# A four-layer image network on one core: the batch loop turned, convolutions without their zero borders, one group less of lead in layer 3

## The chip, the cores and the metric

The kernel runs on one core of a Trainium2 chip. A core has five engines that follow their own instruction streams and wait for each other by semaphores: TensorE (PE in the profile; its weight loads are PEld), VectorE (DVE), ScalarE (ACT), GpSimd (POOL) and SyncE (SP, which here issues the transfers). The metric is the device time of one execution in microseconds; lower is better.

## The reference

The input `x` has 8 images of 128 channels and 64 x 64 pixels, in fp32. Four layers follow each other:

```python
# layer 0: attention over the 4096 pixels
theta, phi, g = W_theta @ x, W_phi @ x, W_g @ x          # 64 x 4096 each
attn = softmax(theta.T @ phi, axis=-1)                   # 4096 x 4096
x = x + w_last @ (attn applied to g)
# layer 1: 3x3 convolution with dilation 3, padding 3, 128 -> 64 channels, batchnorm, gelu, fft2
F2 = fft2(gelu(batchnorm(conv2d(x, conv_w, padding=3, dilation=3))))
x = x + concatenate([abs(ifft2(channel_attention(F2))), abs(ifft2(gate(F2.real) * F2))])
# layer 2: 3x3 convolution, 64x64 -> 66x66, 128 channels; 2x up, leaky relu, 2x down, 12-tap filters
x = down(leaky_relu(up(conv2d(x, w, padding=2) + b_conv) ))
# layer 3: linear attention over tokens with layer norms on keys and values, then a two-product MLP
m  = x @ (qkv attention folded into one 128 x 128 matrix)
out = gelu(o2 @ gelu(o1 @ m) + x)
```

## The kernel before

One batch (image) is worked at a time in a loop over the 8 batches, which every engine runs for itself (`Fori(0, B)`: one copy of the code, with a branch back at its end). The order of work on each engine is written out by hand; there is no scheduler. Where a result of full precision is wanted, a value is kept as a high and a low part (names ending in H and L) and multiplied in two or three products.

**Projections** (`prep`, lines 312 to 339 for TensorE). A batch's columns are cut into `NB` = 8 blocks of 512 pixels. For block k TensorE makes the products theta (line 317, bank 0 or 1), phi (line 324, bank 2 or 5) and g (line 334, four small ones, bank 6 or 7). ScalarE copies each result out as its high part, VectorE subtracts for the low part (lines 1020, 1025, 1027). From block 1 on, four products of the preceding block (`maxpass`, line 346) go between them, and VectorE takes the row maxima of the scores from these (`maximum`, line 1036); the last four stand behind block 7. Then TensorE runs six matmuls whose result isn't used (`keep_warm`, line 309), the maxima are turned into a row (line 353), and the attention's scores begin (line 359).

**Attention** is a loop over 8 blocks, followed by **layer 1**: `conv1` computes 8 groups of 8 rows; for each of the 9 taps and the two parts of the padded image one matmul of 8 x 64 = 512 columns adds into one bank (line 441). **Layer 2**: `conv2` computes 11 groups of 6 rows of 66 pixels, 9 taps times three products, 396 columns each (line 548), with transposes and the resampling of the last column strip between them. `resample` then goes over the channels in pairs, in an inner loop of 31 turns (`Fori(0, NGR // 2 - 1)`): up along rows (lines 620 to 622), up along columns (630 to 632), down along columns (640).

**Layer 3** (`keys_values`): `down_rows(p)`, p = 0 to 7, makes block p of the layer's input by 32 small products (line 671); ScalarE copies the even ones out of their bank, VectorE the odd ones. `tokens(q)`, q = 0 to 15, makes keys and values of 256 pixels (line 681), and `product(q - 3)` their sums (line 689). `down_rows` stands two blocks ahead of the tokens that read it.

**The MLP** (`mlp`) closes the batch: for each block k a first product (line 737, bank 0 or 1), a gelu on ScalarE into `uu` (line 991), a second product (line 730, bank 6 or 7), the addition of `X` on VectorE into `tt` (line 1310), a second gelu into `oo`. SP waits for that, sends the block out, and then loads the next batch's block of `X`. Only then do the branch and the next batch's projections come. The core of it is:

```python
for k in range(NB):
    ...
    pe.matmul(bank[k % 2][:, :], GTm[:, :], X[:, k * BW:(k + 1) * BW], start=True, stop=True).then_inc(u_ready, 1)
    if k >= 1:
        second(k - 1)
second(NB - 1)
```

GpSimd, at the head of a batch, fills constant rows of two tiles as soon as the first addition of the MLP is done, copies phi's blocks (line 1411), and after the fourth of them sets the borders of layer 1's padded image to zero.

Of the kernel before, what the change touches and what calls it, by code (L numbers as in the profile page):

```python
# [5 lines left out]
B, C, H, W = 8, 128, 64, 64  # L6
# [46 lines left out]
START = 4  # L53
# [14 lines left out]
def past_round(e, third):  # L68
    g = 3 * (e - PAST_AT) + third
    return g if 0 <= g < NRG + 2 else None  # L70

# [7 lines left out]
def build(nc, T, out):  # L79
# [3 lines left out]
    with ctx:  # L83
# [19 lines left out]
        eps5, eps6 = sb("eps5", [128, 1]), sb("eps6", [128, 1])  # L103
# [101 lines left out]
        psT = (bank[2], bank[3], bank[6], bank[7])  # L205
        psS, psA, psYH, psYL, psZ = bank[0:NS], bank[3:5], bank[5], bank[6], bank[7]
# [48 lines left out]
        def _(sp):  # L255
# [49 lines left out]
        def _(pe):  # L305
# [5 lines left out]
            def prep(b):  # L311
                for k in range(NB):
                    xk = X[:, k * BW:(k + 1) * BW]
                    pe.wait_ge(x_in[k], (b + 1) * 16)
                    if k >= 2:
                        pe.wait_ge(thL_done, b * NB + (k - 1))
                    pe.matmul(bank[k % 2][:, :], wth2[:, :], xk, start=True, stop=True).then_inc(th_ready, 1)
                    if k >= 1:
                        pe.wait_ge(phL_done, b * NB + k)
                        maxpass(b * NB, 0, 4 * k - 4)  # L320
                        maxpass(b * NB, 0, 4 * k - 3)
                    if k >= 2:
                        pe.wait_ge(phL_done, b * NB + (k - 1))
                    pe.matmul(bank[(2, 5)[k % 2]][:, :], wph2[:, :], xk, start=True, stop=True).then_inc(ph_ready, 1)
                    if k >= 1:
                        maxpass(b * NB, 0, 4 * k - 2)
                        maxpass(b * NB, 0, 4 * k - 1)
                    if k >= 2:
                        pe.wait_ge(g_done, b * NB + (k - 1))
                    else:  # L330

                        pe.wait_ge(t_done, b * NB + START)
                    for s in range(4):
                        last = pe.matmul(bank[6 + k % 2][:, s * CB:(s + 1) * CB], X[:, k * BW + s * 128:k * BW + (s + 1) * 128],
                                         wg[:, :], start=True, stop=True)
                    last.then_inc(g_ready, 1)
                pe.wait_ge(phL_done, (b + 1) * NB)
                for s in range(MC - 4, MC):
                    maxpass(b * NB, 0, s)
# [85 lines left out]
            def conv1(b):  # L425
                for r in range(NB):
# [111 lines left out]
            def conv2(b):  # L538
                for e, r in enumerate(CONV_ORDER):
# [4 lines left out]
                    n = 0  # L544
                    for t in range(TAPS):
                        ky, kx = divmod(t, 3)
                        for wt, part in ((w3H, PH2), (w3H, PL2), (w3L, PH2)):
                            last = pe.matmul(bank[e % 2][:, 0:CROWS * HC], wt[:, t, :], part[:, CROWS * r + ky:CROWS * r + ky + CROWS, kx:kx + HC],  # L548
# [125 lines left out]
            def keys_values(b):  # L674
# [50 lines left out]
            def mlp(b):  # L725
                def second(k):
                    pe.wait_ge(u_done, b * NB + (k + 1))
                    if k >= 2:
                        pe.wait_ge(t_done, b * NB + (k - 1) + START)
                    pe.matmul(bank[6 + k % 2][:, :], o2t[:, :], uu[:, k % 2, :], start=True, stop=True).then_inc(o2_ready, 1)  # L730

                keep_warm(bank[2], 2)
                pe.wait_ge(gt_done, b + 1)
                for k in range(NB):
                    if k >= 2:
                        pe.wait_ge(u_done, b * NB + (k - 1))
                    pe.matmul(bank[k % 2][:, :], GTm[:, :], X[:, k * BW:(k + 1) * BW], start=True, stop=True).then_inc(u_ready, 1)
                    if k >= 1:
                        second(k - 1)
                second(NB - 1)  # L740

            def layers(b):
# [8 lines left out]
                mlp(b)  # L751
# [4 lines left out]
            with pe.Fori(0, B) as b:  # L756
                prep(b)
                pe.wait_ge(g_done, (b + 1) * NB)
                pe.wait_ge(thL_done, (b + 1) * NB)
                plain(pe)  # L760
                keep_warm(bank[0], 6)
# [3 lines left out]
                pe.wait_ge(thL_done, (b + 1) * NB)  # L765
# [9 lines left out]


        @block.scalar
        def _(act):
            def prep(b):
                for k in range(NB):  # L780
                    ck = slice(k * BW, (k + 1) * BW)
                    act.wait_ge(th_ready, b * NB + (k + 1))
                    act.activation(ThH[:, ck], bank[k % 2][:, :], ACT.Copy).then_inc(thH_done, 1)
                    act.wait_ge(ph_ready, b * NB + (k + 1))
                    act.activation(PhS[:, ck], bank[(2, 5)[k % 2]][:, :], ACT.Copy).then_inc(phH_done, 1)
                    act.wait_ge(g_ready, b * NB + (k + 1))
                    act.activation(gA[:, 4 * k:4 * k + 4, 1:CB + 1], bank[6 + k % 2][:, 0:4 * CB].rearrange("p (s k) -> p s k", s=4), ACT.Copy).then_inc(gh_done, 1)
# [172 lines left out]
            def layer3(b):  # L960
# [9 lines left out]
                for q in range(NG3):  # L970
                    if q % 4 == 0 and q // 2 + 2 < 8:
                        resampled(q // 2 + 2)
# [8 lines left out]
                def final(k):  # L981
                    act.wait_ge(t_done, b * NB + (k + 1) + START)

                    act.wait_ge(out_sem[k % 2], (b * (NB // 2) + k // 2) * 16 + START)
                    act.activation(oo[:, k % 2, :], tt[:, k % 2, :], ACT.Gelu).then_inc(o_done, 1)

                for k in range(NB):
                    act.wait_ge(u_ready, b * NB + (k + 1))
                    if k >= 2:
                        act.wait_ge(o2_ready, b * NB + (k - 1))  # L990
# [543 lines left out]
```

## Time and profile before

| | |
|---|---|
| median of 3 runs | 6123.86 us (6123.35 to 6129.22) |
| the profiled execution | 6127.32 us, its span 6125.5 us |
| TensorE busy | 5833.5 us, 95% of the span, 37264 instructions |
| VectorE, ScalarE, GpSimd busy | 70%, 61%, 50% |
| granted clock of TensorE, mean | 0.989 |
| chain that ended last | TensorE 84%, VectorE 6%, ScalarE 5%, "issue" 4% |

The span is one execution from its first instruction to its last, eight batches after one another, about 763 us from one MLP to the next. "Busy" counts the time in which at least one instruction of an engine runs; a wait is named by what ended it, and "issue" is time in which an engine waited for nothing that the profile shows.

### The profile page before, as it was taken

What the parts mean: (1) busy time and instruction counts of PE and PEld (TensorE: products, weight loads), DVE (VectorE), ACT (ScalarE), POOL (GpSimd) and SP (SyncE); (2) the same over time, 40 slices, a digit from 0 to 9 for tenths busy, and PEclk for the clock granted to TensorE, in tenths of its full rate; (3) what the DMA queues carried; (4) which work ended last, traced back from release to release, by engine and by line L of the source; (5) the groups of instructions that cost most, each with busy time, mean ns of one, the idle gap of its engine ahead of it and who ended that gap; (6) DMA issues with size and microseconds to landing.
All of it is one profiled execution on the core that took longest, in us unless ns stands there. A gap on an engine that the chain in (4) does not pass through costs nothing.

```text
span 6125.5 us, 126943 instructions
## 1 busy us (share of the span) xinstructions
PE 5833.5 (95%) x37264; PEld 4557.7 (74%) x37264; DVE 4295.2 (70%) x8278; ACT 3738.0 (61%) x7171; POOL 3032.9 (50%) x3196
## 2 busy tenths in 40 slices
PE   7999999999999999999999999999999999999999
PEld 5768867788577886778867788677886778867788
DVE  7963689646896468964689646895468954689546
ACT  5874468744686446864468644686446864368644
POOL 5870358702587025870258612686126861268612
PEclk9999999999999999999999999999999999999999
DMA  1000000000000000000000000000000000000000
GB/s 29 1 1 1 1 29 1 1 1 1 29 1 1 1 1 29 1 1 1 4 25 1 1 1 12 17 1 1 1 17 13 1 1 1 23 7 1 1 1 14
DMA packets 22943, 42.51 MB, mean 7 GB/s; under 512 B 4004, under 2 KB 5742, under 8 KB 22382
## 3 DMA queue, kind: packets, MB, share of 16 engines
q1 hardware_dynamic: 22382, 35.76, 1.8%
q8 instruction: 262, 4.29, 0.3%
q14 instruction: 299, 2.45, 0.1%
HBM read 18.98 MB, written 16.78 MB: 6 GB/s over the span
## 4 chain that ended last, share of the span: by engine, by line
PE 84%; DVE 6%; ACT 5%; issue 4%; DMA 1%; SPq 0%; DVEq 0%; POOL 0%; POOLq 0%; ACTq 0%
PE bank L346 8%; PE bank L359 8%; PE bank L548 7%; PE bank L360 7%; PE bank L419 7%; PE bank L389 7%; PE bank L441 5%; PE bank L640 4%; PE bank L671 4%; PE bank L620 2%; DVE mx L1036 2%; PE bank L630 2%; PE bank L461 1%; PE bank L516 1%; PE bank L453 1%
## 5 line engine op out<-in xcount | busy, mean ns | idle before, releaser
L1074 DVE TENSOR_TENSOR PL<-bank,PH 128x512 fp32r<-128x512 f32 x2048 | 1392.2, 683 | 102.4 <-ACT PH L820 100.7
L1036 DVE TENSOR_REDUCE mx<-bank 128x1 f32<-128x512 f32 x2048 | 1384.7, 682 | 94.8 <-PE bank L346 93.7
L820 ACT ACTIVATE PH<-bank 128x512 fp32r<-128x512 f32 x2048 | 1225.5, 598 | 145.5 <-ACT bank L810 19.3
L810 ACT ACTIVATE bank<-bank 128x512 f32<-128x512 f32 x2048 | 1206.3, 589 | 152.7 <-PE bank L360 150.2
L1393 POOL TENSOR_TENSOR sumA<-sumA,PH 128x512 f32<-128x512 f32 x896 | 1175.2, 1312 | 116.8 <-ACT PH L820 112.4
L1393 POOL TENSOR_TENSOR sumB<-sumB,PH 128x512 f32<-128x512 f32 x768 | 996.8, 1298 | 33.0 <-ACT PH L820 32.8
L346 PE MATMUL bank<-PhS,ThH 128*128 128x512 f32 x2048 | 836.5, 415 | 54.3 <-DVE PhS L1025 30.3
L359 PE MATMUL bank<-ThH,PhS 128*128 128x512 f32 x2048 | 838.3, 409 | 38.6 <-DVE PL L1074 36.1
L419 PE MATMUL bank<-PH,gA 128*128 128x512 f32 x2048 | 816.8, 399 | 1.3 <-ACT YH L803 1.3
L389 PE MATMUL bank<-PL,gA 128*65 128x512 f32 x2048 | 813.6, 397 | 1.3 <-DVE PL L1074 0.9
L360 PE MATMUL bank<-ThL,PhA 66*128 66x512 f32 x2048 | 814.5, 398 | 0.0
L346 PEld LDWEIGHTS bank<-PhS,ThH 128*128 128x128 f32 x2048 | 389.7, 191 | 358.9 <-issue 229.3
L1451 POOL CAST XgH<-XhH 66x132 fp32r x512 | 209.0, 408 | 879.3 <-DVE XhL L1192 538.1
L359 PEld LDWEIGHTS bank<-ThH,PhS 128*128 128x128 f32 x2048 | 385.2, 188 | 241.8 <-DVE PL L1074 149.3
L419 PEld LDWEIGHTS bank<-PH,gA 128*128 128x128 f32 x2048 | 387.3, 189 | 107.2 <-issue 16.2
L360 PEld LDWEIGHTS bank<-ThL,PhA 66*128 66x128 f32 x2048 | 386.8, 189 | 60.6
L941 ACT ACTIVATE S1H<-bank 66x276 fp32r<-66x276 f32 x512 | 203.6, 398 | 295.9 <-PE bank L622 295.9
L389 PEld LDWEIGHTS bank<-PL,gA 128*65 128x65 f32 x2048 | 282.7, 138 | 100.1 <-DVE PL L1074 6.0
L640 PE MATMUL bank<-dnw_sb,Yt 128*69 128x64 f32 x4096 | 348.2, 228 | 5.8 <-DVE Yt L1238 5.8
L1439 POOL MEMSET XrH<- 64x1280 f32 x8 | 9.3, 1166 | 668.8 <-DVE X_sb L1167 668.8
L1402 POOL MEMSET PhA<- 2x4096 f32 x8 | 28.0, 3505 | 611.4 <-DVE tt L1310 609.8
L640 PEld LDWEIGHTS bank<-dnw_sb,Yt 128*69 128x69 f32 x4096 | 313.0, 143 | 18.9 <-DVE Yt L1238 8.1
(246 smaller groups left out, 11602.9 us busy)
## 6 DMA issues: line engine op xcount, KB each, us to landing
X_sb<-x SPq DMA_DIRECT2D x64, 256.0 KB, 3.8
out<-oo SPq DMA_DIRECT2D x64, 256.0 KB, 2.8
w<-w SPq DMA_DIRECT2D x1, 576.0 KB
w<-w SPq DMA_DIRECT2D x1, 288.0 KB
wkv<-wkv SPq DMA_DIRECT2D x1, 128.0 KB
dnm_sb<-dnm SPq DMA_DIRECT2D x1, 69.0 KB
wlastH_sb<-wlastH SPq DMA_DIRECT2D x1, 65.0 KB
ident_sb<-ident SPq DMA_DIRECT2D x1, 64.0 KB
```

Of the source, the lines that this page charges most:

```text
L346: pe.matmul(psA[s % 2][:, :], ThH[:, j * BW + t * 128:j * BW + (t + 1) * 128], PhS[:, k * BW:(k + 1) * BW], start=True, stop=True).then_in ...
L359: pe.matmul(psS[T % NS][:, :], PhS[:, i * 128:(i + 1) * 128], ThH[:, blk], start=True, stop=False)
L360: pe.matmul(psS[T % NS][:, :], PhA[:, i * 128:(i + 1) * 128], ThL[:, blk], start=False, stop=True).then_inc(s_ready, 1)
L389: pe.matmul(psYL[0:CB + 1, :], gA[:, i, 0:CB + 1], PL[:, T % NPL, :], start=i == 0, stop=i == MC - 1).then_inc(pvL_done, 1)
L419: pe.matmul(psYH[:, :], gA[:, i, 1:2 * CB + 1], PH[:, T % NPH, :], start=i == 0, stop=i == MC - 1).then_inc(pvH_done, 1)
L548: last = pe.matmul(bank[e % 2][:, 0:CROWS * HC], wt[:, t, :], part[:, CROWS * r + ky:CROWS * r + ky + CROWS, kx:kx + HC], start=n == 0, st ...
L640: last = pe.matmul(bank[6 + s][0:HK, (c * 2 + h) * W:(c * 2 + h + 1) * W], Yt[:, s, c * HU + h * HK:c * HU + (h + 1) * HK], dnw[:, :], sta ...
L810: act.activation(psS[T % NS][:, :], psS[T % NS][:, :], ACT.Exp).then_inc(exp_done, 1)
L820: act.activation(PH[:, T % NPH, :], psS[T % NS][:, :], ACT.Copy).then_inc(ph_done, 1)
L1036: v.reduce_max(mx8[:, j % 2, t, k:k + 1], psA[s % 2][:, :], AX.X).then_inc(a_used, 1)
L1074: v.tensor_tensor(PL[:, T % NPL, :], psS[T % NS][:, :], PH[:, T % NPH, :].bitcast(f32), ALU.subtract).then_inc(pl_done, 1)
L1393: pool.tensor_tensor(to, of, PH[:, T % NPH, :].bitcast(f32), ALU.add).then_inc(sum_step, 1)
```

## The change

It has three parts.

1. **The loop is turned.** The MLP is cut into `first`, `second` (TensorE, VectorE) and `final` (ScalarE). `closing(n)` at a batch's end makes the first products of blocks 0 to 3 and the second products of 0 to 2. `rounds(n, old, new)` makes the projections of batch n and weaves in what is left of the MLP of batch n - 1: in round k `second(k + 3)` up to k = 4 and `first(k + 4)` up to k = 3. The batch loop now runs over 1 to 7; batch 0 stands ahead of it in a copy of its own, and the last MLP's rest stands behind it. The banks are given out anew: theta 0, phi 2, g 5 and the second product 6 have one bank each where they had two, the first product has 1 and 7. VectorE's four maxima of a round stand two before the theta subtraction and two after g's. SP loads a block of `X` before it sends the output. GpSimd sets the borders to zero before the last of its eight copies instead of after the fourth. ScalarE runs one small Gelu at the head of `closing` and one small Exp at the head of a batch, whose result isn't used. Four `keep_warm` matmuls stand before the row products instead of six. Some semaphores count in steps of 3 or 5, and start at 40 instead of 4.
2. **Convolutions without zero borders.** In `conv1` and `conv2` a matmul leaves out the columns and rows that only meet the zero border: with the outer taps 62 of 64 columns, or 64 of 66, and fewer rows in the first and last row groups. `conv1` takes the middle tap first, and `conv2` turns the order of the tap rows in group 0, so that the first matmul of each group covers the whole bank.
3. **Layer 3**: `down_rows` one block ahead instead of two, with ScalarE's and VectorE's copies moved accordingly.

```diff
+def inside(at, n, tap, pad):
+    return slice(max(0, pad - tap - at), min(n, pad + H - tap - at))
+def even(s):
+    return slice(s.start // 2 * 2, (s.stop + 1) // 2 * 2)
...
+        psTh, psPh, psG, psU, psO = bank[0], bank[2], bank[5], (bank[1], bank[7]), bank[6]
...
+                    if more:
+                        sp.wait_ge(t_done, b * (MLP * NB) + (MLP * (k + 1) + START))
+                        sp.dma_start(X[:, ck], x_v[b + 1, :, ck]).then_inc(x_in[k], 16)
                     sp.wait_ge(o_done, b * NB + (k + 1) + START)
                     sp.dma_start(out_v[b, :, ck], oo[:, k % 2, :]).then_inc(out_sem[k % 2], 16)
-                    if more:
-                        sp.wait_ge(t_done, b * NB + (k + 1) + START)
-                        sp.dma_start(X[:, ck], x_v[b + 1, :, ck]).then_inc(x_in[k], 16)
...
+            def second(n, back, k):
+                pe.wait_ge(u_done, n * (MLP * NB) + MLP * (k + 1 - back * NB))
+                if k >= 1:
+                    pe.wait_ge(t_done, n * (MLP * NB) + (MLP * (k - back * NB) + START))
+                pe.matmul(psO[:, :], o2t[:, :], uu[:, k % 2, :], start=True, stop=True).then_inc(o2_ready, 1)
...
+                for k in range(NB):
+                    if new:
+                        theta(k)
+                    if old and k + 3 < NB:
+                        second(n, 1, k + 3)
+                    if new and k >= 1:
+                        pe.wait_ge(phL_done, n * (LOW * NB) + LOW * k)
+                        maxpass(n * NB, 0, 4 * k - 4)
+                        maxpass(n * NB, 0, 4 * k - 3)
+                    if new:
+                        phi(k)
+                    if old and k + 4 < NB:
+                        first(n, 1, k + 4)
+                    if new:
+                        gee(k)
+                    if new and k >= 1:
+                        maxpass(n * NB, 0, 4 * k - 2)
+                        maxpass(n * NB, 0, 4 * k - 1)
...
-                    for t in range(TAPS):
+                    to = bank[r % 2][:, :].rearrange("p (y x) -> p y x", x=W)
+                    for t in (4, 0, 1, 2, 3, 5, 6, 7, 8):
                         ky, kx = divmod(t, 3)
+                        y, x = inside(8 * r, 8, DIL * ky, DIL), even(inside(0, W, DIL * kx, DIL))
                         for part in (PH1, PL1):
-                            last = pe.matmul(bank[r % 2][:, :], w1s[:, t, :], part[:, 8 * r + DIL * ky:8 * r + DIL * ky + 8, DIL * kx:DIL * kx + W],
+                            last = pe.matmul(to[:, y, x], w1s[:, t, :], part[:, shifted(y, 8 * r + DIL * ky), shifted(x, DIL * kx)],
...
+                        if r == 0:
+                            ky = 2 - ky
                         for wt, part in ((w3H, PH2), (w3H, PL2), (w3L, PH2)):
+                            y, x = inside(CROWS * r, CROWS, ky, 2), even(inside(0, HC, kx, 2))
+                            if n == 0:
+                                y, x = slice(0, CROWS), slice(0, HC)
...
                 down_rows(b, 0)
-                down_rows(b, 1)
                 for q in range(NG3 + 3):
-                    if q % 2 == 0 and q // 2 + 2 < 8:
-                        down_rows(b, q // 2 + 2)
+                    if q % 2 == 0 and q // 2 + 1 < 8:
+                        down_rows(b, q // 2 + 1)
...
-                keep_warm(bank[0], 6)
+                keep_warm(bank[0], 4)
...
+            rounds(0, False, True)
+            batch(0)
+            closing(0)
+            plain(pe)
+            with pe.Fori(1, B) as n:
+                rounds(n, True, True)
+                batch(n)
+                closing(n)
+                plain(pe)
+            rounds(B, True, False)
...
-                    if k == 3:
+                    if k == NB - 1:
                         for q in range(2):
                             pool.wait_ge(out_sem[q], b * (NB // 2) * 16 + START)
                         plain(pool)
                         zeros((PH1, PL1), DIL, zero1)
```

The order of TensorE's instructions at the end of a batch, before (lines 737 and 730 are the MLP's products, 756 is the loop's branch):

```order
L730 MATMUL bank<-uu,o2t_sb 128x512
L737 MATMUL bank<-X_sb,GTm_sb 128x512
L730 MATMUL bank<-uu,o2t_sb 128x512
L737 MATMUL bank<-X_sb,GTm_sb 128x512
L730 MATMUL bank<-uu,o2t_sb 128x512 x2
L756 REGISTER_ALU
L756 COMPARE_AND_BRANCH
```

The same work after the change, round 1 of the projections, behind the branch (line 352 is theta, 334 the MLP's second product, 395 `maxpass`, 357 phi, 328 the MLP's first product, 363 g; ISA and REGISTER_ALU rows prepare waits):

```order
L352 MATMUL bank<-X_sb,wth_sb 128x512
L331 REGISTER_ALU
L333 REGISTER_ALU
L334 MATMUL bank<-uu,o2t_sb 128x512
L395 MATMUL bank<-PhS,ThH 128x512 x2
L357 MATMUL bank<-X_sb,wph_sb 128x512
L328 MATMUL bank<-X_sb,GTm_sb 128x512
L363 MATMUL bank<-wg_sb,X_sb 128x64 x4
L393 ISA
L395 MATMUL bank<-PhS,ThH 128x512
L393 REGISTER_ALU
L395 MATMUL bank<-PhS,ThH 128x512
```

The MLP's products 3 to 7 have moved across the branch, one or two into each round.

TensorE in layer 2's convolution, before, in the first tap rows of the second group (line 571 is a transpose between them):

```order
L548 MATMUL bank<-PL_79,w3H_sb 128x396
L548 MATMUL bank<-PH_78,w3L_sb 128x396
L566 ISA
L571 MATMUL bank<-ident_sb,Xc 66x128 x3
L548 MATMUL bank<-PH_78,w3H_sb 128x396
L548 MATMUL bank<-PL_79,w3H_sb 128x396
```

After the change, in its first group, the last tap of one tap row and the first two of the next:

```order
L605 MATMUL bank<-PH_78,w3H_sb 128x6x64
L605 MATMUL bank<-PL_79,w3H_sb 128x6x64
L605 MATMUL bank<-PH_78,w3L_sb 128x6x64
L605 MATMUL bank<-PH_78,w3H_sb 128x5x64
L605 MATMUL bank<-PL_79,w3H_sb 128x5x64
L605 MATMUL bank<-PH_78,w3L_sb 128x5x64
L605 MATMUL bank<-PH_78,w3H_sb 128x330
L605 MATMUL bank<-PL_79,w3H_sb 128x330
```

The matmuls have the same count and order of operands, and fewer columns: 6 rows of 64, 5 rows of 64, 5 rows of 66.

TensorE in the first half of a turn of the resampling loop, before:

```order
L627 REGISTER_ALU
L628 REGISTER_ALU
L630 MATMUL bank<-S1H,upH_sb 128x276
L631 MATMUL bank<-S1L,upH_sb 128x276
L632 MATMUL bank<-S1H,upL_sb 128x276
L640 MATMUL bank<-dnw_sb,Yt 69x64 x4
L616 REGISTER_ALU
L620 MATMUL bank<-upH_sb,XgH 66x138
```

After the change:

```order
L684 REGISTER_ALU
L685 REGISTER_ALU
L687 MATMUL bank<-S1H,upH_sb 128x276
L688 MATMUL bank<-S1L,upH_sb 128x276
L689 MATMUL bank<-S1H,upL_sb 128x276
L694 REGISTER_ALU
L697 MATMUL bank<-dnw_sb,Yt 69x64 x4
L673 ISA
L677 MATMUL bank<-upH_sb,XgH 66x138
```

The matmuls are the same; one register instruction has come in ahead of the down products, and one has turned into another kind.

## Rows read from the trace of the kernel before

**Rows 1.** Page, part 1: busy us, share of the span, instructions.

```profile
PE 5833.5 (95%) x37264; PEld 4557.7 (74%) x37264; DVE 4295.2 (70%) x8278; ACT 3738.0 (61%) x7171; POOL 3032.9 (50%) x3196
```

**Rows 2.** Waits of TensorE: what was waited for, total us, times, longest us.

```profile
PE bank L317 <- issue: 23.7, 7, 4.8
```

**Rows 3.** Timeline, batch 4 to 5: start, us, engine, line, idle before.

```profile
4579.81 1.98 PE L737 MATMUL bank<-X_sb,GTm_sb 128*128 128x512 f32 x4
...
4582.59 1.02 PE L737 MATMUL bank<-X_sb,GTm_sb 128*128 128x512 f32 x2
...
4582.79 0.69 DVE L1310 TENSOR_TENSOR tt<-bank,X_sb 128x512 f32<-128x512 f32 x1 [3.03 <-PE bank L730]
...
4583.45 1.02 PE L730 MATMUL bank<-uu,o2t_sb 128*128 128x512 f32 x2
...
4593.98 1.13 PE L730 MATMUL bank<-uu,o2t_sb 128*128 128x512 f32 x2 [0.71 <-ACT uu L991]
...
4599.89 2.07 PE L317 MATMUL bank<-X_sb,wth_sb 128*128 128x512 f32 x2 [4.79 <-issue]
```

**Rows 4.** Stretches: length, busy PE, PEld, DVE, ACT, POOL, clock, DMA, GB/s.

```profile
4600.00:4606.00 6.00, 6.00 (x15) 3.54 (x15) 1.65 (x3) 2.86 (x4) 0.60 (x1) 0.52 0.18 50
4627.75:4632.38 4.63, 4.03 (x19) 2.25 (x18) 4.19 (x8) 1.58 (x3) 0.61 (x1) 1.00 0.00 0
```

**Rows 5.** Timeline of TensorE, one round of projections.

```profile
4629.29 0.71 PE L346 MATMUL bank<-PhS,ThH 128*128 128x512 f32 x2 [0.47 <-DVE PhS L1025]
4629.84 1.02 PE L324 MATMUL bank<-X_sb,wph_sb 128*128 128x512 f32 x2
4630.64 1.07 PE L346 MATMUL bank<-PhS,ThH 128*128 128x512 f32 x2
4631.54 1.00 PE L334 MATMUL bank<-wg_sb,X_sb 128*128 128x64 f32 x8
4632.38 1.08 PE L317 MATMUL bank<-X_sb,wth_sb 128*128 128x512 f32 x2
```

**Rows 6.** Timeline, end of the projections, VectorE and TensorE.

```profile
4640.48 1.39 DVE L1036 TENSOR_REDUCE mx<-bank 128x1 f32<-128x512 f32 x2 [0.25 <-PE bank L346]
...
4640.94 2.64 PE L309 MATMUL bank<-w3H_sb 128*128 128x512 f32 x6
...
4645.31 0.47 PE L359 MATMUL bank<-ThH,PhS 128*128 128x512 f32 x1
```

**Rows 7.** Timeline of TensorE: layer 1's convolution, layer 2's, short matmuls.

```profile
4223.83 0.41 PE L441 MATMUL bank<-PH,w1s_sb 128*128 128x512 f32 x1
4224.07 0.41 PE L441 MATMUL bank<-PL,w1s_sb 128*128 128x512 f32 x1
...
4358.62 0.34 PE L548 MATMUL bank<-PL,w3H_sb 128*128 128x396 f32 x1
...
4359.35 0.35 PE L548 MATMUL bank<-PH,w3L_sb 128*128 128x396 f32 x1
...
4376.09 0.27 PE L593 MATMUL bank<-upL_sb,XrH 128*120 128x138 f32 x1
4376.20 0.27 PE L594 MATMUL bank<-upH_sb,XrL 128*120 128x138 f32 x1
```

**Rows 8.** Chain of work, layer 3: start us, us, what.

```profile
4535.20 3.57 PE bank L671 x32
...
4542.47 3.57 PE bank L671 x32
...
4564.28 0.93 PE bank L681 x4
...
4567.98 0.93 PE bank L681 x4
```

**Rows 9.** Timeline of TensorE, inner loop of the resampling in layer 2.

```profile
4470.22 0.70 PE L640 MATMUL bank<-dnw_sb,Yt 128*69 128x64 f32 x8
4470.89 0.28 PE L620 MATMUL bank<-upH_sb,XgH 128*66 128x138 f32 x1
```

More of the change, by code:

```diff
@@ L52 @@
 SETUP = 12
-START = 4
+START = 40
+LOW, MLP = 3, 5
 def chans(g):
@@ new lines, in first @@
+            def first(n, back, k):
+                if k >= 2:
+                    pe.wait_ge(u_done, n * (MLP * NB) + MLP * (k - 1 - back * NB))
+                pe.matmul(psU[k % 2][:, :], GTm[:, :], X[:, columns(k)], start=True, stop=True).then_inc(u_ready, 1)
+            def second(n, back, k):
[3 more added lines that the diff above has]
+                pe.matmul(psO[:, :], o2t[:, :], uu[:, k % 2, :], start=True, stop=True).then_inc(o2_ready, 1)
@@ new lines, in closing, with rounds, theta, phi @@
+            def closing(n):
+                keep_warm(bank[2], 2)
+                pe.wait_ge(gt_done, n + 1)
+                first(n, 0, 0)
+                first(n, 0, 1)
+                second(n, 0, 0)
+                first(n, 0, 2)
+                second(n, 0, 1)
+                first(n, 0, 3)
+                second(n, 0, 2)
+            def rounds(n, old, new):
+                def theta(k):
+                    pe.wait_ge(x_in[k], n * 16 + 16)
+                    if k >= 1:
+                        pe.wait_ge(thL_done, n * (LOW * NB) + LOW * k)
+                    pe.matmul(psTh[:, :], wth2[:, :], X[:, columns(k)], start=True, stop=True).then_inc(th_ready, 1)
+                def phi(k):
+                    if k >= 1:
+                        pe.wait_ge(phL_done, n * (LOW * NB) + LOW * k)
+                    pe.matmul(psPh[:, :], wph2[:, :], X[:, columns(k)], start=True, stop=True).then_inc(ph_ready, 1)
+                def gee(k):
+                    if k >= 1:
+                        pe.wait_ge(g_done, n * (LOW * NB) + LOW * k)
@@ L342, in maxpass @@
+                if new:
+                    pe.wait_ge(phL_done, n * (LOW * NB) + LOW * NB)
+                    for s in range(MC - 4, MC):
+                        maxpass(n * NB, 0, s)
             def maxpass(g, j, s):
@@ L755, in _, with batch @@
             pe.wait_ge(setup, SETUP)
[L756 to L759, printed above, removed]
+            def batch(b):
+                pe.wait_ge(g_done, b * (LOW * NB) + LOW * NB)
+                pe.wait_ge(thL_done, b * (LOW * NB) + LOW * NB)
+                pe.wait_ge(t_done, b * (MLP * NB) + START)
                 plain(pe)
-                keep_warm(bank[0], 6)
+                keep_warm(bank[0], 4)
                 rows(b * NB)
@@ new lines, in rounds, with theta, phi, gee @@
+            def rounds(n, old, new):
+                def theta(k):
+                    act.wait_ge(th_ready, n * NB + (k + 1))
+                    act.activation(ThH[:, columns(k)], psTh[:, :], ACT.Copy).then_inc(thH_done, 1)
+                def phi(k):
+                    act.wait_ge(ph_ready, n * NB + (k + 1))
+                    act.activation(PhS[:, columns(k)], psPh[:, :], ACT.Copy).then_inc(phH_done, 1)
+                def gee(k):
+                    act.wait_ge(g_ready, n * NB + (k + 1))
+                    act.activation(gA[:, 4 * k:4 * k + 4, 1:CB + 1], psG[:, 0:4 * CB].rearrange("p (s k) -> p s k", s=4), ACT.Copy).then_inc(gh_done, 1)
+                for k in range(NB):
+                    if new:
+                        theta(k)
+                        phi(k)
+                    if old and k + 4 < NB:
+                        first(n, 1, k + 4)
+                    if new:
+                        gee(k)
+                    if old and k + 3 < NB:
+                        final(n, 1, k + 3)
@@ L1362, in _ @@
                 layer3(b)
+            rounds(0, False, True)
+            batch(0)
+            closing(0)
+            with v.Fori(1, B) as n:
+                rounds(n, True, True)
+                batch(n)
+                closing(n)
+            rounds(B, True, False)
         @block.gpsimd
```

177 lines of the change are left out of this document (80 added, 97 removed).

## The prediction

> **What bounds the kernel now.** I read the page first. TensorE is busy for 95% of the span and no other engine for more than 70% [rows 1]; the reader is to see that a microsecond counts only where it leaves TensorE's own stream or one of its few idle places. The waits of TensorE come next: the one that this change works on is "issue" before the theta product, 23.7 us in 7 times, so 3.4 us at each return of the batch loop [rows 2]. The timeline around the return from batch 4 to 5 shows what surrounds it [rows 3]: the multilayer perceptron (MLP) of the old batch begins at 4579.81, its products alternate 0.86 us apart (4582.59 to 4583.45), its last one starts at 4593.98, TensorE then stands idle for 4.79 us, and the next batch's first theta product starts at 4599.89 and takes 2.07 us. That product is slow because the granted clock over the first six microseconds is 0.52, the lower of its two levels (1.2 and 2.4 GHz), after the idle time; in a later round it is 1.00 [rows 4]. The same stretches show the round of projections itself, 4.63 us with TensorE busy for 4.03 and VectorE for 4.19: the two pass work to each other and both are nearly full. Last I read the convolutions, whose matmuls follow each other without a gap [rows 7], layer 3's chain [rows 8] and the resampling loop [rows 9].
>
> **The boundary between two batches, before.** From the MLP's first product at 4579.81 to the first score at 4645.31 it is 65.50 us [rows 3, 6]. The parts: 20.08 to the first theta product; then 41.98 to the end of the last row maximum, 4640.48 + 1.39 = 4641.87; then 3.44 to the score. Inside the 41.98, round 0 (theta, phi and g at full speed 0.86, 0.80 and 0.84, sum 2.50 [rows 3, 5]) takes 2.50 / 0.52 = 4.8; seven rounds take 7 x 4.63 = 32.4; 4.8 are left for the tail.
>
> **The boundary after.** Work on both sides of the loop's turn stays the same in amount; what changes is what stands beside what. (a) The closing part holds four first and three second products. The second products now share one bank, so each waits until VectorE has added the one before: 1.02 + 0.69 [rows 3] and two hand-offs, an estimated 0.34 (one of 0.25, as VectorE waits for TensorE in [rows 6], and a shorter one), 2.05 in all, where the pace was 1.72 (two products 0.86 apart). The earliest second product stands one pace ahead of 4582.59, 1.9 us in, so the third starts at 1.9 + 2 x 2.05 = 6.0. (b) From the last product's start to the first theta product I keep the 5.91 of now (4593.98 to 4599.89), since the loop's return still stands between them: 11.9, against 20.08. (c) Five second and four first products, 9 x 0.86 = 7.7, now go into rounds 0 to 4. Round 0 becomes 0.86 + 0.86 + 0.80 + 0.86 + 0.84 = 4.22 at full speed; if the clock is at 0.52 for the same 6 us these do 3.1 of it, and 1.1 is left: 7.1. In rounds 1 to 3 TensorE's sum is 0.86 + 0.86 + 0.80 + 0.86 + 0.84 and two pairs of row-maximum products at 0.55 (4629.29 to 4629.84), 5.32 [rows 5]; VectorE's is 4.19 + 0.69 = 4.88, so TensorE bounds; of its present idle time of 0.60 I leave a third, 5.5 each. Round 4 has no first product, and VectorE's 4.88 bounds it, 4.9. Rounds 5 to 7 keep 4.63, the tail 4.8. Sum 7.1 + 16.5 + 4.9 + 13.9 + 4.8 = 47.2. (d) Two of the six filling matmuls before the row products go; they run at 0.44 each [rows 6], so 3.44 becomes 2.56 if these set the end there, and stays if VectorE's reductions do; I take the first. Together 11.9 + 47.2 + 2.6 = 61.7, a saving of 3.8 per boundary. Bounds for it: zero or a little below, if the single banks cost 0.9 more in each of four rounds; 8.9, as rival C works out. The return here is longer than the mean 3.4 [rows 2], but it stands on both sides and cancels.
>
> Seven boundaries give -26.6. Batch 0's projections stand alone and lose only two filling matmuls, -0.8. Batch 7's MLP stands alone with the single bank: 8 x (2.05 - 1.72) = +2.7. The next X load is issued ahead of the output on SP's queue; it waits for the addition of its block and nothing that is not already done by then, and the first theta product needs block 0 alone. GpSimd's zeroing moves behind seven of the eight copies, beside rounds of 4.63 or more with GpSimd busy for 0.61 in one [rows 4]. Both at nothing; their cover is the length of the rounds.
>
> **The convolutions.** By the shapes, layer 1's loses per batch 1320 columns in each edge row group and 192 in each of the six others, 3792; layer 2's loses 1950 in each of two edge groups and 204 in each of nine, 5736. Sum 9528. The matmuls follow at 0.24 us for 512 columns and at (4359.35 - 4358.62) / 4 = 0.183 for 396 [rows 7], 0.469 and 0.461 ns per column; the line between the two has 0.50. With 0.468: 4.46 us per batch, -35.7 in all. The matmuls follow each other without a gap, so all of it lies on the path. Bounds: at 0.50, -38; and 0, if weight loads set the pace of the shorter matmuls. Against this zero: 138 columns, with weights as large within a tenth, follow at 0.11 [rows 7], and the smallest trimmed matmul has 256 columns, at which 0.468 gives 0.12.
>
> The Trainium skill ("TensorE: Matmul & The Clock Gate", section "Back-to-back issue gap") gives an isolated matmul N/2.4 + 2.5 ns, and says that streams go faster than that formula. For 512 columns the formula has 216 ns and this stream shows 240, so the trace is above both. By its slope the term would be an estimated -31.8 in place of -35.7.
>
> **Layer 3.** One upfront group of row products goes (3.57), one pair of token steps changes from without such a group to with one: 7.27 (4535.20 to 4542.47) in place of 3.70 (4564.28 to 4567.98) [rows 8]. -3.57 + 7.27 - 3.70 = 0.0. The copy out of a group has a whole pair, over 7 us, until it is read. Bounds -4 and +4 per batch if a copy is late or the first pair starts earlier; nearest to the rows is 0.
>
> **The resampling loop** isn't meant to change, but its sequencer instructions do: one more register step ahead of the down products, and larger counts. The steps are short: the next product follows 0.67 after the down products begin, whose own time is 0.70 [rows 9]. 8 x 31 turns at 0.02 us, estimated: +5. Bounds -5 and +20 (0.08 a turn, a little under the 0.11 of one short matmul [rows 7]).
>
> **Sum.** The profiled execution took 6127.3. 6127.3 - 26.6 - 0.8 + 2.7 - 35.7 + 0 + 5 = 6071.9. The median of the runs is 3.5 below the profiled execution: **6068**.
>
> **Rivals.**
> - C, the turn hides more: with MLP work of both kinds on hand the clock doesn't fall for the projections. Then round 0 costs 4.2 and not 7.1 (-2.9), and rounds 1 to 3 go at VectorE's 4.88 (-1.9, where TensorE's copies overlap better); 0.3 goes from the tail: 8.9 per boundary, 36 more in all, 6033. For it: the fall follows idle time, and there is less of it elsewhere. Against it: the 4.79 idle stays.
> - B, the weave gives nothing: four single banks in place of double ones make TensorE and VectorE wait in turn, 0.9 per round in four. Then 6068 + 26.6 = 6095. For it: both engines are near full in a round [rows 4]. Against: the added 1.72 per round is work with no maximum behind it, so it fills the waits.
> - E, the trimmed matmuls go no faster, held by their weight loads (PEld is busy for 74% [rows 1]): 6068 + 35.7 = 6104. Against it the 0.11 at 138 columns.
> - D, slower: the program of each engine is about twice as long, and the inner loops lie elsewhere in it. The long return costs 3.4 us now [rows 2] and the resampling loop's returns show none [rows 9]. If the new place made each of 31 x 7 inner returns cost as much, +738 us, about 6800; it decides against the gain from 20 such returns on (68 / 3.4). Against it: the loop's body is as short as before.
>
> Beside D stands a rule of the Trainium skill ("Runtime: NRT & Kernel Launch", section "Instruction fetch mechanics"): a taken branch whose target is outside the current two pages of instructions waits for a fetch. The trace agrees for the long return with its 3.4; no row here shows it for a short loop.
>
> **How the numbers follow.** Forecast 0.55 (own range 6045 to 6085: 10 either way for the boundaries, and the resampling loop's bounds), C 0.16, B 0.14, E 0.09, D 0.06. Range 6032 to 6104: it holds all but D and the outer halves of C and E. 0.2%, 12 us, is about what a measurement of this kernel can tell from no change, so faster means below 6112: forecast, C, B and E, 0.94, less 0.04 for B and E coming together or D with few returns, 0.90; that and a hundredth of D make 0.05 for no change; the rest of D is 0.05 for slower.
>
> **What would show it.** In the profile after: theta product to theta product 5.5 in rounds 1 to 3; idle "issue" before the first theta still about 3.4 on average and clock near 0.5 behind it; first closing product to first score near 62; conv matmuls of 62 to 64 columns a row at 0.465 ns per column; layer 3's pairs at 7.27; resampling turn unchanged within 0.1. Wrong if the inner loop shows idle "issue", if the trimmed matmuls stay at 0.24 and 0.18, or if rounds with MLP work take over 6.

## The result

The changed kernel takes 6051.1 us (median of 4 runs, 6047.6 to 6057.1) against 6123.6 before; the ratio is 0.9881, with a 95% interval of 0.9864 to 0.9898. It is faster, as forecast, by 1.2%, and by 72 us where I had 56. The result lies in the range of 6032 to 6104 and in the likeliest case's own of 6045 to 6085, near its lower end. The parts did not come out alike, though: two were undersized, one oversized, and one had the wrong sign.

The page of the profile after, and the wait that answers to [rows 2]:

```profile
span 6047.1 us, 126248 instructions
...
PE 5763.1 (95%) x37248; PEld 4525.3 (75%) x37248; DVE 4292.9 (71%) x8278; ACT 3746.8 (62%) x7187; POOL 3034.7 (50%) x3196
```
```profile
PE bank L352 <- issue: 21.2, 6, 4.3
...
PE bank L687 <- issue: 0.4, 1, 0.4
```

TensorE's busy time fell by 70 us ([rows 1] had 5833.5), most of the 78 us between the two traces, and not by fewer instructions: the mean granted clock rose from 0.989 to 0.995, and matmuls got shorter. A clock share of 0.006 is an estimated 36 us of 6050, if TensorE sets the pace throughout: about half of the gain is time at the lower clock that is gone. The loop's return still costs 3.5 us of idle time each time, but there are six returns instead of seven. The resampling loop's returns (line 687) show no such idle time, apart from one of 0.4.

Both traces cut into stages, in us over all eight batches. A stage runs from the first matmul of its line to its last, what lies between two is a row of its own, and a boundary runs from the MLP's first product to the next batch's first score:

| stage | before | after | difference | forecast |
|---|---|---|---|---|
| start to the first score | 73.4 | 71.3 | -2.1 | -0.8 |
| seven boundaries | 452.6 | 409.0 | -43.5 | -26.6 |
| last MLP | 18.5 | 24.0 | +5.4 | +2.7 |
| attention | 2731.5 | 2726.6 | -4.8 | 0 |
| convolution, layer 1 | 302.1 | 288.5 | -13.6 | -14.2 |
| convolution, layer 2 | 567.4 | 554.4 | -13.0 | -21.5 |
| between the two | 654.2 | 655.7 | +1.5 | 0 |
| resampling loop | 803.8 | 795.5 | -8.4 | +5 |
| layer 3, both its rows | 522.1 | 522.2 | +0.1 | 0 |

The differences sum to 78.4 us and not to 72, because the execution profiled before took 3.7 us more than its median and the one after 2.2 less. Attention, in which nothing was changed, gave 4.8: at its end the granted clock falls in four batches before and in two after, which is worth about 1.1 us a batch, and batch 0, in its own copy of the code, takes 339.2 us where it took 341.0.

The timeline of TensorE after, around the return from batch 5 to 6, counted from 0, which answers to [rows 3] (the same return, called there the one from batch 4 to 5):

```profile
4517.26 1.98 PE L328 MATMUL bank<-X_sb,GTm_sb 128*128 128x512 f32 x4
...
4519.14 1.12 PE L334 MATMUL bank<-uu,o2t_sb 128*128 128x512 f32 x2
...
4523.17 1.12 PE L334 MATMUL bank<-uu,o2t_sb 128*128 128x512 f32 x2
...
4528.24 2.07 PE L352 MATMUL bank<-X_sb,wth_sb 128*128 128x512 f32 x2 [3.94 <-issue]
4530.10 1.91 PE L334 MATMUL bank<-uu,o2t_sb 128*128 128x512 f32 x2
...
4535.54 1.08 PE L352 MATMUL bank<-X_sb,wth_sb 128*128 128x512 f32 x2
...
4540.84 1.02 PE L352 MATMUL bank<-X_sb,wth_sb 128*128 128x512 f32 x2
...
4551.47 1.02 PE L352 MATMUL bank<-X_sb,wth_sb 128*128 128x512 f32 x2
...
4555.93 1.02 PE L352 MATMUL bank<-X_sb,wth_sb 128*128 128x512 f32 x2
...
4577.21 0.47 PE L408 MATMUL bank<-ThH,PhS 128*128 128x512 f32 x1
```

The reader is to see the five steps of the forecast in it: the closing part's third second product 5.9 after its start (6.0 was forecast); idle at the return; round 0 at the lower clock, 7.30 (7.1); rounds 1 to 3 at 5.31 (5.5); round 4 at 4.46 (4.9). From 4517.26 to 4577.21 it is 59.95, against 65.50 in [rows 3, 6]. And the first boundary, from batch 0 to 1, where the loop is entered and nothing branches back:

```profile
764.84 1.10 PE L334 MATMUL bank<-uu,o2t_sb 128*128 128x512 f32 x2
766.07 1.12 PE L352 MATMUL bank<-X_sb,wth_sb 128*128 128x512 f32 x2
767.03 1.02 PE L334 MATMUL bank<-uu,o2t_sb 128*128 128x512 f32 x2
...
770.45 1.08 PE L352 MATMUL bank<-X_sb,wth_sb 128*128 128x512 f32 x2
```

There theta follows 1.23 after the closing product, round 0 takes 4.38, and the whole boundary 53.2, at a granted clock of 1.00 where the return from 5 to 6 has a mean of 0.94.

### The profile page after: what moved, and what is told of

It is laid out like the page before. It is cut to its first block, busy times and chain, and to the rows that moved or that the text cites. A ratio compares the mean times of both kernels' runs of the same rounds, so it can differ in the third digit from the quotient of the medians.

```text
span 6047.1 us, 126248 instructions
## 1 busy us (share of the span) xinstructions
PE 5763.1 (95%) x37248; PEld 4525.3 (75%) x37248; DVE 4292.9 (71%) x8278; ACT 3746.8 (62%) x7187; POOL 3034.7 (50%) x3196
## 4 chain that ended last, share of the span: by engine, by line
PE 86%; ACT 5%; DVE 4%; issue 4%; SPq 0%; DMA 0%; DVEq 0%; POOL 0%; POOLq 0%; ACTq 0%
PE bank L395 8%; PE bank L408 8%; PE bank L409 7%; PE bank L468 7%; PE bank L605 7%; PE bank L438 7%; PE bank L492 4%; PE bank L697 4%; PE bank L728 4%; PE bank L677 2%; PE bank L687 2%; PE bank L679 1%; PE bank L512 1%; PE bank L567 1%; PE bank L504 1%
## 5 line engine op out<-in xcount | busy, mean ns | idle before, releaser
L1293 DVE TENSOR_TENSOR XhL<-bank,XhH 66x384 fp32r<-66x384 f32 x176 | 96.0, 553 | 282.8 <-ACT XhH L993 282.8
```

## Experiments

**Each part alone.** `e1_conv` is the kernel before with the diff's convolution part and nothing else; `e2_turn` is the changed kernel with the old `conv1`, `conv2` and layer 3.

```diff
# e1_conv: before, plus
+                            last = pe.matmul(to[:, y, x], w1s[:, t, :], ...)
+                            last = pe.matmul(to[:, y, x], wt[:, 3 * ky + kx, :], ...)
# e2_turn: after, back to
+                down_rows(b, 1)
+                            last = pe.matmul(bank[r % 2][:, :], w1s[:, t, :], ...)
```

> The kernel before with the trimmed convolutions alone. Theory 1 (each part acts in its own stage): the two convolution stages shorten as in the changed kernel, 37.76 to 36.07 us and 70.92 to 69.30 us a batch, and no other stage moves: 8 x 3.3 = 27 us, about 6097 us. Theory 2 (my term, every column at 0.468 ns): 35.7 us, about 6088 us. Rival (the shorter convolutions also move where the lower clock falls elsewhere): other stages change by more than 5 us in all.

Measured: 6091.2 us, ratio 0.9951 (0.9934 to 0.9967). The stages shorten to 36.05 and 69.36 a batch, as theory 1 has it. The rival is not settled: in the trace the boundaries are 9 us shorter and the resampling 4, through stretches at the lower clock that fall elsewhere, but the median is 29 us below that of the kernel before, only 2 more than theory 1 has, and the runs of the kernel before (6117.9 to 6130.5) differ by more than that.

> The changed kernel with the old convolutions and the old lead in layer 3, so the turned loop alone. Theory 1 (parts add up): 6051 + 27 = 6078 us; boundaries 53 us for the first, 59 for the other six, 24 at the end, the resampling of batch 0 at 95 us and of the others at 100, layer 3 with its row products 65.3 us as before. Rival (the new lead in layer 3 is worth time that the stages hide): over 6082 us.

Measured: 6080.2 us, 0.9931 (0.9915 to 0.9948). The first boundary takes 53.1, the last MLP 23.9, batch 0's resampling 95.0, layer 3 the old 522.2. The two parts come to 29 and 40 us, together 69 of the 72: they add, within intervals of some 10 us on each, and the new lead in layer 3 is worth nothing, as forecast.

**What the loop's return costs.** Both kernels are the changed one; in the first (`e7_outer`) the batch loop is written out, in the second (`e8_both`) the inner resampling loops as well, on every engine that has them. The diff shows TensorE's lines alone.

```diff
-            with pe.Fori(1, B) as n:
+            for n in range(1, B):
...
-                with pe.Fori(0, NGR // 2 - 1) as j:
+                for j in range(NGR // 2 - 1):
```

> The changed kernel with the batch loop written out eight times on every engine, the inner resampling loops kept. Theory 1 (the branch back costs the idle time, the half clock behind it and, through the batch register, the slower turn of the resampling loop): the six boundaries that have a return go from 59.3 to 53.2 us (-36.5), seven resamplings from 100.06 to 95.1 (-34.7): about 5980 us. Rival A (the first boundary is short for another reason, such as an early X or an old clock): boundaries stay at 59, about 6016 us. Rival B (eight times the code has to be fetched while it runs): idle time named issue inside the stages, no gain or a loss, 6051 us or more.

Measured: 5975.1 us, 0.9762 (0.9745 to 0.9778). All seven boundaries take 54.1 to 54.6, 1 us more than expected, and all eight resamplings 94.7 to 95.0. Attention, which I had left out, went from 2726.6 to 2716.0 in all. In the waits of TensorE, "issue" before theta has gone; what is left is a wait for the load of X, and 0.4 us a batch in the resampling:

```profile
PE bank L352 <- DMA X_sb<-x: 4.5, 4, 1.5
...
PE bank L687 <- issue: 3.5, 8, 0.4
```

So the return cost about 5 us at each boundary, idle time and lower clock together, and rivals A and B fall: the code is several times as long, and what got longer is little: layer 3 in two batches, by 2.8 us each, at the lower clock, and the first boundary by 1.

> The batch loop and the inner resampling loops both written out. Theory 1 (a turn of the resampling loop is held by the branch and register work at its end): the half turn without a branch takes 1.337 us in batch 0 of the changed kernel, so two take 2.67 in place of 2.77: 0.10 x 31 x 8 = 25 us less than with the batch loop alone written out, about 5955 us. Rival A (the chain through the engines sets the turn): as with the batch loop alone written out, about 5980. Rival B (code fetch): slower than that.

Measured: 5940.3 us, 0.9702 (0.9686 to 0.9718). A resampling takes 90.85, 4.0 less, where 3.1 was expected. So the loop's own work, its branch, counts and addresses from registers, held the turn, and rival A (the chain through the engines) falls. In the changed kernel's trace the same turn can be read in both copies of the code, by the first up product of each half, first of batch 0 and then of batch 5:

```profile
641.06 0.28 PE L677 MATMUL bank<-upH_sb,XgH 128*66 128x138 f32 x1
...
642.40 0.26 PE L677 MATMUL bank<-upH_sb,XgH 128*66 128x138 f32 x1
...
643.87 0.28 PE L677 MATMUL bank<-upH_sb,XgH 128*66 128x138 f32 x1
...
4400.94 0.26 PE L677 MATMUL bank<-upH_sb,XgH 128*66 128x138 f32 x1
...
4402.47 0.27 PE L677 MATMUL bank<-upH_sb,XgH 128*66 128x138 f32 x1
...
4403.87 0.26 PE L677 MATMUL bank<-upH_sb,XgH 128*66 128x138 f32 x1
```

2.81 against 2.93, and over all turns 2.77 against 2.94: where the batch number is a constant the turn is shorter. That the counts the engines wait for are cheaper to make there is the likely reason. The loops of all engines were written out at once, and with them VectorE's and GpSimd's addresses became constants; which of these sets the turn was not tried apart.

**Why layer 2's convolution gave 13 us and not 21.** TensorE's timeline after, in that convolution's first row group:

```profile
4283.52 0.35 PE L605 MATMUL bank<-PL,w3H_sb 128*128 128x396 f32 x1
4283.70 0.35 PE L605 MATMUL bank<-PH,w3L_sb 128*128 128x396 f32 x1
4283.90 0.34 PE L605 MATMUL bank<-PH,w3H_sb 128*128 128x384 f32 x1
4284.08 0.34 PE L605 MATMUL bank<-PL,w3H_sb 128*128 128x384 f32 x1
4284.26 0.35 PE L605 MATMUL bank<-PH,w3L_sb 128*128 128x384 f32 x1
4284.44 0.32 PE L605 MATMUL bank<-PH,w3H_sb 128*128 128x320 f32 x1
4284.60 0.32 PE L605 MATMUL bank<-PL,w3H_sb 128*128 128x320 f32 x1
```

6 x 64 columns follow at 0.18 to 0.19 like 6 x 66, while 5 x 64 follow at 0.16: a missing row saves time, a missing column does not. Over all of them the mean distance is 185.2 ns for 6 x 64 and 186.1 for 6 x 66. Four kernels change one side of these matmuls each, and `e3_rows` takes the column trim away (the changed parts of the lines alone):

```diff
# e3_rows
-    even(inside(0, HC, kx, 2))
+    slice(0, HC)
# e4_dest: the destination without gaps
-    to[:, y, x]
+    bank[e % 2][:, 0:ny * nx].rearrange("p (y x) -> p y x", x=nx)
# e5_source: the source without gaps
-    part[:, shifted(y, CROWS * r + ky), shifted(x, kx)]
+    flat[:, at:at + ny * nx].rearrange("p (y x) -> p y x", x=nx)
# e10_start0, e11_start4: rows of 64 from another column
+    slice(0, 64)    # slice(4, 68) in e11_start4
```

> The changed kernel, with layer 2's convolution trimmed in rows alone: every matmul has full rows of 66 columns again. Theory 1 (in that convolution rows of 64 columns run no faster than rows of 66, only missing rows save time): the stage stays at 69.3 us a batch. Theory 2 (by columns, 0.468 ns each, with 120 matmuls of 6 x 64 a batch and some shorter ones): the outer columns were worth 0.6 to 0.8 us, 70.0 us. Layer 1's convolution stays at 36.06.

Measured: 6053.1 us (one run), the stage at 69.23: theory 1. The column trim of layer 2 was worth nothing.

> The changed kernel; in layer 2's convolution a matmul of rows of 64 writes its columns one after the other in the bank, without the gap of two between rows, so the sums there land in the wrong columns. Theory D (the gaps in the destination cost the time): 6 x 64 columns go from 185.2 to 180 ns apart, the stage from 69.3 to 68.7 us. Theory S (the start of the source rows costs it): 185.2 stays.

Measured: 6051.7, 6 x 64 at 185.1 ns, the stage at 69.30. Theory D falls.

> The changed kernel; in layer 2's convolution a matmul reads its columns one after the other from the padded image, from the start of a padded row, without the jumps between rows, so it multiplies the wrong pixels. Theory S (the row starts in the source cost the time): 6 x 64 columns go from 185.2 to 180 ns apart, and 6 x 66 may fall too. Theory D (the gaps in the destination): 185.2 stays.

Measured: 6036.0, 384 columns at 175.2 ns, 396 at 180.3, the stage at 66.88: theory S, and by more than I had said.

> The changed kernel; in layer 2's convolution the rows of 64 are read from column 0 of the padded row instead of column 2, so from a place 8 bytes earlier (other pixels than they should). Theory A (where a row starts in the source sets what a row costs; the rows of 64 start two columns in, 8 bytes): 6 x 64 columns fall from 185.2 to about 180 ns apart, as the 64-wide rows of layer 1 have it (29.9 a row), the stage from 69.3 to 68.6 us. Theory B (any 64 of 68 columns cost it): 185.2 stays.

> The same with the rows of 64 read from column 4, 16 bytes into the padded row. Theory A with steps of 16 bytes: as from column 0, about 180 ns. Theory A with longer steps: between 180 and 185.2, and other than from column 0. Theory B: 185.2 stays.

Measured: 176.0 and 175.9 ns, less than the 180 expected, the stage at 67.6 in both; 6041.8 and 6038.3 us. Theory B falls: for rows of 64 it is the place where a row starts. A padded row is 68 words long, 17 times 16 bytes, and rows of 64 that start at column 0 or 4 are 9 ns faster per matmul than rows that start at column 2. The jumps between the rows cost less than 1 ns: 176.0 with them, 175.2 without in `e5_source`. The first matmuls from column 0:

```profile
4281.57 0.34 PE L605 MATMUL bank<-PL,w3H_sb 128*128 128x384 f32 x1
4281.74 0.34 PE L605 MATMUL bank<-PH,w3L_sb 128*128 128x384 f32 x1
4281.92 0.35 PE L605 MATMUL bank<-PH,w3H_sb 128*128 128x396 f32 x1
4282.11 0.35 PE L605 MATMUL bank<-PL,w3H_sb 128*128 128x396 f32 x1
```

The Trainium skill ("SBUF — State Buffer", "Specifications (TRN2)") says that SBUF is read in lines of 16 bytes and that each step to a new line costs. For the rows of 64 these runs agree: from column 0 or 4 a row lies in 16 such pieces, from column 2 in 17. Rows of 66 lie in 17 from columns 0, 1 and 2, and in the kernel before they follow at 185 to 187 ns from all three. But a bare count doesn't give everything: in `e12_left` below, rows of 66 start at column 3, lie in 18 pieces and follow at 184 ns. What a row costs beyond these cases is open. The Trainium skill ("PSUM — Partial Sum Buffer", "Specifications (TRN2)") says that any pattern with gaps in PSUM slows matmuls significantly; `e4_dest` shows nothing of it, 185.1 ns without gaps and 185.2 with.

**The last MLP.** In the changed kernel's rest of it a first product stands behind a second product that waits; `e9_last`, with both loops written out as in `e8_both`, swaps the two after the last batch.

```diff
+                    if old and not new and k + 4 < NB:
+                        first(n, 1, k + 4)
                     if old and k + 3 < NB:
                         second(n, 1, k + 3)
...
-                    if old and k + 4 < NB:
+                    if old and new and k + 4 < NB:
                         first(n, 1, k + 4)
```

> Batch and inner loops written out, and after the last batch the first product of a block ahead of the second product of the block before it. Theory (in the changed kernel's rest of the last MLP, a first product stands behind the second product that waits for an addition, so the gelu stands in the chain, 2.72 us a block against 2.06 in the closing part): the last stage goes from 24.0 to about 21.3 us, the total from 5940 to about 5937 us, within what runs differ by. Rival (the chain there is set by the one bank): 24.0 stays.

Measured: the last stage at 21.47, the total 5939.3, ratio 0.9696 (0.9680 to 0.9712), which can't be told from 0.9702. The rows of the changed kernel that it answers to show the gelu in the chain, at 2.72 a block:

```profile
6036.53 1.13 PE L334 MATMUL bank<-uu,o2t_sb 128*128 128x512 f32 x2 [0.74 <-ACT uu L832]
6037.50 1.02 PE L328 MATMUL bank<-X_sb,GTm_sb 128*128 128x512 f32 x2
6039.26 1.13 PE L334 MATMUL bank<-uu,o2t_sb 128*128 128x512 f32 x2 [0.74 <-ACT uu L832]
```

**A version that beats both.** `e12_left` gives layer 2's image its border on the left side alone, four columns wide, so that the rows of 64 start at column 4; a row's right border is the next row's left one.

```diff
-    PH2[:, 2 + 8 * q:10 + 8 * q, 2:2 + W]
+    PH2[:, 2 + 8 * q:10 + 8 * q, LEFT:LEFT + W]    # LEFT = 4
...
```

> The last version (both loops written out, the last MLP's order turned) with the image of layer 2's convolution padded by four columns on the left and none on the right, where a row's right border is the left border of the next row, so that the rows of 64 start 16 bytes into a padded row. Theory A (row start): 6 x 64 columns at 176 ns as in the run that read from column 4, the stage from 69.4 to 67.6 us a batch, 8 x 1.75 = 14 us: 5939 - 14 = 5925 us. Rival (the zeroing and the copies into the new layout get slower and the convolution waits for them): the stage before it, 81 to 82.5 us, grows by what the stage saves.

Measured: the convolution at 67.43 a batch, 15.8 us less in all, and 5936.9 us, 0.9697 (0.9684 to 0.9711): no gain in the total. The resampling grew from 90.75 to 92.16 a batch, 11 us, and the stretch ahead of the convolution from 81.6 to 82.5, 7 us. Neither is the rival; both are the clock. Two stretches of 4 us at the resampling's head in batch 5 (length, busy time of five engines, granted clock seventh from the left), and the idle time in the first of them:

```profile
4284.23:4288.23 4.00, 2.85 (x21) 1.94 (x18) 1.35 (x3) 1.39 (x4) 2.24 (x7) 1.00 0.00 0
4288.23:4292.23 4.00, 3.79 (x27) 3.82 (x28) 2.31 (x6) 1.42 (x4) 1.46 (x4) 0.57 0.02 4
```
```profile
4284.23 1.64 PE L324 MATMUL bank<-w3H_sb 128*128 128x512 f32 x6
4286.69 0.28 PE L686 MATMUL bank<-upH_sb,XgH 128*66 128x138 f32 x1 [0.83 <-POOL XgL L1567]
```

The stretch between the convolutions takes 81.0 us in some batches and 82.5 in others, in every kernel here. In each batch with 82.5 the granted clock falls behind TensorE's wait at the head of that stretch, and in none with 81.0. The first 10 us of it in the changed kernel, in batch 4 (81.0) and in batch 5 (82.5), and the wait in both:

```profile
3447.86:3457.86 10.00, 7.66 (x123) 7.59 (x124) 3.06 (x5) 4.48 (x7) 1.27 (x8) 1.00 0.01 2
4200.16:4210.16 10.00, 7.66 (x99) 7.63 (x99) 2.62 (x4) 3.85 (x6) 1.27 (x8) 0.83 0.01 2
```
```profile
3450.20 2.97 PE L504 MATMUL bank<-eyecg_sb,Fc 128*64 128x68 f32 x45 [2.34 <-ACT Fc L913]
...
4202.50 3.79 PE L504 MATMUL bank<-eyecg_sb,Fc 128*64 128x68 f32 x36 [2.34 <-ACT Fc L913]
```

In `e9_last` the clock falls there in three batches, in `e12_left` in all eight, which is the 7 us. What decides whether it falls is not shown: the wait is 2.34 us in both batches above, and at the resampling's head TensorE is idle for 0.81 us in `e9_last` too, where the clock falls in no batch.

`e13_warm` puts nine filling matmuls where six stand.

```diff
-                keep_warm(bank[0], 6)
+                keep_warm(bank[0], 9)
```

> The version with the padded left border, with nine matmuls of unused result instead of six between layer 2's convolution and the resampling, where TensorE stands idle for 0.83 us and the lower clock follows in every batch. Theory (the gain of the padded border came back as the lower clock at the head of the resampling, and filling the idle time keeps the clock up): the stretches at the lower clock there go, the resampling returns from 92.16 to 90.75 us a batch, 8 x 1.4 = 11 us: about 5926 us. Rival (the fall has another cause): resampling stays at 92.2, 5937 us; if the fillings stand in the way, more.

Measured: 5924.9 us, ratio 0.9676 (0.9663 to 0.9690), the resampling at 90.77. The same place:

```profile
4282.95 2.32 PE L324 MATMUL bank<-w3H_sb 128*128 128x512 f32 x9
4285.43 0.28 PE L686 MATMUL bank<-upH_sb,XgH 128*66 128x138 f32 x1 [0.16 <-POOL XgL L1567]
```
```profile
4286.00:4290.00 4.00, 3.33 (x35) 2.95 (x35) 2.55 (x6) 2.07 (x6) 2.31 (x7) 1.00 0.02 4
4290.00:4294.00 4.00, 4.00 (x54) 4.00 (x53) 3.41 (x9) 2.44 (x7) 2.33 (x7) 1.00 0.01 2
```

The theory holds for the resampling: its part of the gain had been given back as lower clock, and three matmuls of no use brought it out. The intervals of the two ratios still touch at 0.9684 to 0.9690; the stage leaves no doubt. This version is 197 us faster than the kernel before and some 126 faster than the changed one. Filling the wait between the convolutions was not tried.

## Why the prediction was right or wrong

- **The sum** came within 17 us, but in part by luck: the boundaries gave 17 us more than forecast and the resampling loop 13 more, attention 5 that I had not counted, while the convolutions gave 9 less and the last MLP cost 3 more.
- **The boundary** was right in its mechanism and sized too small: 61.7 forecast, 59.3 the mean of the six that have a return. A return gave 5.5 us on the mean where I had 3.8, 10 us more in all. The step from the closing part to theta came out as forecast, 8.3 shorter on the mean (8.2). The rounds came out better: round 0 6.5 on the mean (7.1), rounds 1 to 3 5.31 (5.5), round 4 4.46 (4.9), against round 5 at 5.2, which I had kept at 4.63.
- **"Seven boundaries give -26.6"** also failed for the first of the seven: it is entered without a branch back, so neither the idle 3.5 nor the lower clock stands there, and it gave 10.6 where I had 3.8. `e7_outer` shows that this is the cause, as every boundary goes to 54 once no branch is left.
- **The last MLP** was sized by the one bank (+2.7) and took +5.4. I kept the closing part's pace of 2.05 for a place where the order is another; with the order turned it takes 21.5. The +3.0 that is left I put down to the one bank, near the +2.7; a version with two banks there was not run.
- **The convolutions**: "with 0.468: 4.46 us per batch" held for layer 1 (13.6 of 14.2) and for the missing rows of layer 2, and failed for its missing columns. I had taken the cost per column from matmuls with whole rows, and had not asked what a row's start costs. Rival E named a floor by the weight loads; the 256-column matmuls at 125 ns show that there is none at that size; for rows of 64 it is the place where they start.
- **Layer 3** at 0.0 was right, to 0.1 us.
- **The resampling loop**, +5, had the wrong sign. The 0.02 us a turn came from no row, and no run shows it: at the full clock a turn in the loop's copy takes 2.94 us before and after. I looked at the register step that was added and not at the second copy of the loop, where the batch number is a constant: 5 us of the 8.4 come from that copy's faster turn, the rest from stretches at the lower clock that no longer fall at the loop's head in some batches.
- **Rival C** (the clock doesn't fall) came true at the one boundary without a return, where the idle time that it had kept is gone too, and there for round 0 alone: rounds 1 to 3 took 5.3 there as well, not 4.88. **Rival B** came nowhere: the rounds took 5.31, near the bare sum of 5.32. **Rival D** did not come: no idle "issue" at the inner returns. The rule of the Trainium skill that stands beside it ("Runtime: NRT & Kernel Launch", "Instruction fetch mechanics") agrees with the long return's 3.5 us, and with its going once the code is straight; that the idle time is a fetch, no run shows.

## What to carry to other kernels

Ask of a loop's return what it costs together: here 3.5 us of idle time and some microseconds at the lower clock, and in a short inner loop the counting at its end, 0.3 us or so in a turn of 2.9. Here the weaving gave 40 us, and writing the loops out gave 111 more on top of it. Whether writing out alone would have done was not tried. When columns are cut out of a matmul, look where its rows start in memory before counting a gain per column. When a stage gets shorter, look at the clock of the stages around it: here the whole gain of one stage came back in two others, and three filling matmuls in an idle time brought 11 us of it out again.

## What was not expected of the hardware

In layer 2's convolution, rows of 64 fp32 words that start 8 bytes past a multiple of 16 cost a matmul 1.5 ns per row more than rows that start on one (185.2 against 176.0 ns for six rows), as much as if the cut columns were still there. Gaps of 8 bytes between the rows of the destination cost nothing that shows. A program with its batch loop written out eight times, 5975 us against 6051, shows no idle time by its length beyond 0.4 us a batch. The same idle time of TensorE, 2.34 us at the same place, is followed by the lower clock in some batches and not in others, and that alone makes two lengths of the stage behind it, 81.0 and 82.5 us.
